# Two layers on one core: the seam between them rebuilt, and the first head's halves moved in layer 0's steps

**Profile.** One profiled execution on the slowest core, in us unless ns is written; L12 is line 12 of the kernel. 1 busy time (PEld: TensorE's weight loads), 2 busy tenths in 40 slices (PEclk: granted clock), 3 DMA queues, 4 the chain that ended last, 5 costly groups with the idle time before them and its releaser, 6 DMA issues.

```text
span 1194.5 us, 19758 instructions
## 1 busy us (share of the span) xinstructions
PE 1125.6 (94%) x6680; PEld 920.3 (77%) x6680; DVE 850.9 (71%) x2371; ACT 567.2 (47%) x1421; POOL 579.5 (49%) x435
## 2 busy tenths in 40 slices
PE   6997899998999999678999999999999999999998
PEld 5786777876877877557888888788888887888886
DVE  6976576766676666577686777676776777676777
ACT  4425455454545456153544535445545454454353
POOL 5766754453536352273733534627345436255241
PEclk9998999999999999889999999999999999999999
DMA  7257555526353431340200201102003002011021
GB/s 254 99 186 212 144 179 137 171 80 174 107 177 119 130 98 72 110 152 1 80 10 16 73 1 36 54 1 63 27 2 87 2 18 71 1 44 45 1 89 71
DMA packets 47619, 101.37 MB, mean 85 GB/s; under 512 B 6048, under 2 KB 14880, under 8 KB 47520
## 3 DMA queue, kind: packets, MB, share of 16 engines
q1 hardware_dynamic: 47520, 100.11, 27.6%
HBM read 85.40 MB, written 14.68 MB: 84 GB/s over the span
## 4 chain that ended last, share of the span: by engine, by line
PE 35%; DVE 8%; ACT 6%; POOL 3%; issue 3%; DMA 2%; SPq 0%; DVEq 0%; ACTq 0%; POOLq 0%
PE c_gp L147 8%; PE c_gp L149 8%; PE c_gp L148 8%; ACT c_pr L1505 4%; PE c_gp L1439 3%; DVE c_cross L1612 3%; POOL a_w_l L1774 2%; PE c_s_ps L1412 2%; PE c_t_ps L1429 2%; DVE c_p_l L1651 2%; DMA c_w_raw<-in_w 2%; PE c_gp L1443 1%; DVE c_q_rot L1619 1%; PE c_s_ps L147 1%; PE c_s_ps L149 1%
## 5 line engine op out<-in xcount | busy, mean ns | idle before, releaser
L147 PE MATMUL c_gp<-xnT_h,a_w_h 128*128 128x512 f32 x384 | 156.3, 407 | 6.8 <-DVE c_v_l L1623 5.0
L149 PE MATMUL c_gp<-xnT_h,a_w_l 128*128 128x512 f32 x384 | 152.8, 398 | 0.0
L148 PE MATMUL c_gp<-xnT_l,a_w_h 128*128 128x512 f32 x384 | 151.9, 396 | 0.0
L1505 ACT ACTIVATE c_pr<-c_pr,c_negm 128x128 f32<-128x128 f32 (+1 forms) x256 | 113.0, 443 | 40.4 <-DVE c_negm L1634 40.1
L1774 POOL TENSOR_TENSOR a_w_l<-c_w_raw,a_w_h 128x512 fp32r<-128x512 f32 x77 | 99.7, 1300 | 59.1 <-ACT a_w_h L1480 59.1
L794 ACT ACTIVATE a_pr<-a_pr,a_negm 128x128 f32<-128x128 f32 (+1 forms) x256 | 98.9, 449 | 57.3 <-DVE a_negm L943 57.3
L1785 POOL TENSOR_TENSOR c_q_rot<-c_q_rot,c_cross 128x512 f32<-128x512 f32 x64 | 82.9, 1296 | 85.4 <-DVE c_q_rot L1619 85.3
L1612 DVE TENSOR_TENSOR c_cross<-c_gp,c_sin 64x512 f32<-64x512 f32 x160 | 110.2, 689 | 7.1 <-PE c_gp L149 3.5
L949 DVE TENSOR_TENSOR a_pT_l<-a_t_ps,a_pT_h 128x384 f16<-128x384 f32 x128 | 71.2, 556 | 60.3 <-ACT a_pT_h L800 57.9
L147 PE MATMUL c_gp<-a_w_h,c_oT_h 128*128 128x512 f32 x256 | 104.6, 409 | 0.0
L1634 DVE CUSTOM_DVE_ANT_0 c_pr<-c_s_ps,c_causal 128x128 f32<-128x128 f32 (+1 forms) x256 | 73.9, 354 | 40.4 <-PE c_s_ps L1412 39.5
(11 more groups left out here) (185 smaller groups left out, 3116.4 us busy)
## 6 DMA issues: line engine op xcount, KB each, us to landing
c_w_raw<-in_w SPq DMA_DIRECT2D x77, 256.0 KB, 2.6
a_qT<-qs SPq DMA_DIRECT2D x64, 128.0 KB, 3.4
a_kT<-qs SPq DMA_DIRECT2D x64, 128.0 KB, 3.6
a_raw_z<-in_gu_z SPq DMA_DIRECT2D x14, 512.0 KB, 4.6
a_raw_w<-in_gu_w SPq DMA_DIRECT2D x14, 512.0 KB, 3.7
a_raw_s<-in_gu_s SPq DMA_DIRECT2D x14, 512.0 KB, 4.1
qs<-a_qs_h SPq DMA_DIRECT2D x16, 256.0 KB, 2.5
qs<-a_qs_l SPq DMA_DIRECT2D x16, 256.0 KB, 2.3
```

The source lines that it names most:

```text
L147: pe.matmul(out, lh, rh, start=(k == ks[0]), stop=False)
L148: pe.matmul(out, lh, rl, start=False, stop=False)
L149: last = pe.matmul(out, ll, rh, start=False, stop=(k == ks[-1]))
L1505: act.activation(pr[:, c, at], pr[:, c, at], ACT.Exp, bias=negm[:, s % 2, i:i + 1], scale=-1.0, accum_out=psum[:, s % 2, i:i + 1]).then_in ...
```

**Timings so far.**

| what | before |
|---|---|
| median of 3 executions (lowest to highest) | 1196.17 us (1193.28 to 1197.45) |
| profiled execution: its time, its span | 1196.6 us, 1194.5 us |
| PE, DVE, ACT, POOL busy, share of the span | 94%, 71%, 47%, 49% |
| PE busy in 110 to 200, 200 to 300, 300 to 400, 400 to 460 us | 81.35, 94.64, 96.50, 58.97 us |
| PE busy in 480 to 500, 500 to 520, 520 to 540 us | 11.57, 14.75, 14.97 us |
| granted clock in the same three stretches | 0.83, 0.83, 0.91 |
| low half of the turned probabilities, on DVE (L949) | 0.556 us, 128 times |
| a split's low half on POOL, 128 x 512 (L1774) | 1.300 us |
| PE waited for the last normalised attention output (L658 for L958) | 2.6 us |

**Computes.**

```python
x = L0_attn_hidden_states                      # (4, 256, 512)
xn = layernorm(x)
s = L0_attn(xn)   # q, k, v = clip(xn @ Wqkv.T); layer norm of q and k; 32 heads of 16; ALiBi, causal softmax; @ Wout.T
g = silu(L0_ffn(xn))   # dequantised 512x1792: (silu(xn @ gate) * (xn @ up)) @ down
x = x + s * g
xn = layernorm(x)
s = L1_attn(xn)   # tokens in sequences of 256; rope; 32 query heads of 128 on 8 key heads; causal; @ wo
g = silu(xn @ (alpha * sign(W)).T + bias)      # alpha = mean(|W|) of each output row
x = x + s * g
```

**Change tried.** In layer 0's steps, the copy of head 0's turned probabilities (`turned_hi(s - 1, 0)` on ACT, `turned_lo(s - 1, 0)` on DVE) moves from the second third of the step to a place between the two heads' exponentials, and behind the masks. At the seam, three more weight units of layer 1 are loaded and split within layer 0; the turns of the norm stand later in PE's plan; POOL makes the reciprocal deviation ahead of the sums; layer 1's first list, its loads and the orders of ACT, DVE and POOL there are rearranged. What it computes is the same. Of the diff, hunks that only renumber loads or move buffers are left out.

```diff
@@ -154,7 +154,7 @@
     return -(-at // 32) * 32
 
 
-NORM_TURNS = ((NS + 1, 2), (NS + 2, 0), (NS + 2, 1), (NS + 2, 2))
+NORM_TURNS = ((NS + 2, 0), (NS + 2, 1), (NS + 2, 2), (NS + 2, 2))
 
 
 def plan_layer0():
@@ -222,8 +222,9 @@
                 put_ffn(at)
             for piece in outs.get(at, ()):
                 put_other(at, piece)
-            if at in NORM_TURNS:
-                put_other(at, ("N", NORM_TURNS.index(at), 0, 0))
+            for t in range(4):
+                if at == NORM_TURNS[t]:
+                    put_other(at, ("N", t, 0, 0))
     assert n == len(ffn)
     return pe
 
@@ -294,10 +295,11 @@
         kT = [over(f"kT{i}", [P, 2, PAIRS, S], early_at + (i * 12 + 4) * S * 4, F32R) for i in range(2)]
         w_raw = over("w_raw", [P, WR, D], early_at)
         w1_h = over("w1_h", [P, NW, D], early_at, F32R)
-        pre_raw = over("pre_raw", [P, 3, D], early_at + 3 * D * 4)
+        pre_raw = [over(f"pre_raw{i}", [P, 3, D], early_at + (3 + 3 * i) * D * 4) for i in range(2)]
         st, mv, ve, rs = sb("st", [P, 2, 6]), sb("mv", [P, NT, 2]), sb("ve", [P, NT]), sb("rs", [P, NT])
         wo_h = sb("wo_h", [P, KT, D], F32R)
         wo_l = sb("wo_l", [P, KT, D], F32R)
+        xn1 = over("xn1", [P, 2, D], aligned(nc.sbuf_base))
         qs_h = sb("qs_h", [P, 2, 2 * S], F32R)
         lnv = sb("lnv", [P, 5, KT])
         qk_st, qk_mv, qk_ve, qk_rs, qk_nm = (sb("qk_st", [P, 4, 6]), sb("qk_mv", [P, 4, 2]), sb("qk_ve", [P, 4]),
...
@@ -584,7 +584,11 @@
                 if s == NS - 4:
                     sp.wait_ge(s_done, NS - 4)
                     for u in range(3):
-                        sp.dma_start(pre_raw[:, u, :], d["w1"][0, u, :, :]).then_inc(pre_loaded[u], 16)
+                        sp.dma_start(pre_raw[0][:, u, :], d["w1"][0, u, :, :]).then_inc(pre_loaded[u], 16)
+                if s == NS:
+                    sp.wait_ge(s_done, NS)
+                    for u in range(3, 6):
+                        sp.dma_start(pre_raw[1][:, u - 3, :], d["w1"][0, u, :, :]).then_inc(pre_loaded[u], 16)
                 if s == NS - 1:
                     sp.wait_ge(gp_full, full_no["U", NI - 1, 1])
                     sp.dma_start(x_in[:, :, :], d["x"][0:HALF, :].rearrange("(t p) n -> p t n", p=P)).then_inc(in_loaded[0], 16)
@@ -826,8 +830,11 @@
 
             def pre_hi(u):
                 act.wait_ge(pre_loaded[u], 16)
-                act.wait_ge(s_done, NS - 4)
-                act.copy(w1_h[:, u, :], pre_raw[:, u, :]).then_inc(c_w_hi, 1)
+                if u < 3:
+                    act.wait_ge(s_done, NS - 4)
+                else:
+                    act.wait_ge(c_w_lo, 3)
+                act.copy(w1_h[:, u, :], pre_raw[u // 3][:, u % 3, :]).then_inc(c_w_hi, 1)
 
             weight_hi(0)
             ln.act_hi(act, 0)
@@ -859,10 +866,11 @@
                     turned_hi(s - 2, 1)
                 if s < NS:
                     exps(s, 0)
+                if 0 <= s - 1 < NS:
+                    turned_hi(s - 1, 0)
+                if s < NS:
                     exps(s, 1)
                 for p in range(3):
-                    if p == 1 and 0 <= s - 1 < NS:
-                        turned_hi(s - 1, 0)
                     for it, half in late:
                         hidden_hi(it, half)
                     late = []
@@ -883,6 +891,8 @@
                         swish1(t)
                     if s == NS - 2:
                         pre_hi(p)
+                    if s == NS + 1:
+                        pre_hi(3 + p)
 
         @block.vector
         def _(dve):
...
@@ -1046,9 +1057,9 @@
                 if s == 0:
                     value_lo(B - 1, 0)
                     value_lo(B - 1, 1)
+                if 0 <= s - 1 < NS:
+                    turned_lo(s - 1, 0)
                 for p in range(3):
-                    if p == 1 and 0 <= s - 1 < NS:
-                        turned_lo(s - 1, 0)
                     if p == 2 and s % 4 == 1 and s >= 5:
                         normalise(s // 4 - 1)
                     for use in done[s][p]:
...
@@ -1170,16 +1183,17 @@
                     for op, j in DEQUANT.get(3 * s + p, ()):
                         if op != "sub":
                             dequant(pool, op, j)
+                    for t in STATS.get(3 * s + p, ()):
+                        ln1.pool_rstd(pool, t)
                     for t in WEIGH.get(3 * s + p, ()):
                         pool.wait_ge(weighed1, t + 1)
                         pool.wait_ge(in_loaded[0], 16)
                         pool.tensor_tensor(x_in[:, t, :], x_in[:, t, :], facc[:, t, :], ALU.add).then_inc(summed1, 1)
-                    for t in STATS.get(3 * s + p, ()):
-                        ln1.pool_rstd(pool, t)
-                    if s == NS - 1:
+                    if s == NS - 1 or s == NS + 1:
+                        u = p if s == NS - 1 else 3 + p
                         pool.wait_ge(deq_lo, len(JOBS))
-                        pool.wait_ge(c_w_hi, p + 1)
-                        pool.tensor_tensor(w1_l[:, p, :], pre_raw[:, p, :], w1_h[:, p, :].bitcast(F32),
+                        pool.wait_ge(c_w_hi, u + 1)
+                        pool.tensor_tensor(w1_l[:, u, :], pre_raw[u // 3][:, u % 3, :], w1_h[:, u, :].bitcast(F32),
                                            ALU.subtract).then_inc(c_w_lo, 1)
         return late_at, w1_h, w1_l
 
@@ -1249,8 +1263,8 @@
                 ORDER[J, p] = [("k", J + 1), ("q", J + 1, 0), "turn01", ("q", J + 1, 1), "turn2", gone[3], "pv", ("v", J + 1)]
             else:
                 ORDER[J, p] = [gone[3], ("f", 4), "turn01", ("f", 5), "turn2", ("f", 6), "pv", ("f", 7)]
-        ORDER[0, 0] = [("tv", 0), ("q", 0, 2), ("ln", 2), ("q", 0, 3), "turn01", ("f", 2), "turn2", ("ln", 3), ("f", 3), "pv", None]
-        FIRST = [("k", 0), ("q", 0, 0), ("q", 0, 1), ("alpha",), ("v", 0), ("ln", 0), ("f", 0), ("f", 1), ("ln", 1)]
+        ORDER[0, 0] = [("tv", 0), ("q", 0, 2), ("q", 0, 3), "turn01", ("ln", 2), ("f", 2), "turn2", ("ln", 3), ("f", 3), "pv", None]
+        FIRST = [("k", 0), ("q", 0, 0), ("q", 0, 1), ("v", 0), ("alpha",), ("ln", 0), ("f", 0), ("f", 1), ("ln", 1)]
         LAST = [("out", NJ - 1, t) for t in range(4)]
 
 
@@ -1316,24 +1330,21 @@
         def _(sp):
             def load(n):
                 g, u = LOADS[n]
-                if n >= 3 + RAW:
+                if n >= 6 + RAW:
                     sp.wait_ge(w_lo, n - RAW + 1)
-                sp.dma_start(w_raw[:, (n - 3) % RAW, :], d["w1"][g, u, :, :]).then_inc(raw_loaded[(n - 3) % RAW], 16)
+                sp.dma_start(w_raw[:, (n - 6) % RAW, :], d["w1"][g, u, :, :]).then_inc(raw_loaded[(n - 6) % RAW], 16)
 
             for dst, src in ((cos, d["cos"]), (sin, d["sin"])):
                 sp.dma_start(dst[:, :], src).then_inc(const_loaded, 16)
-            sp.dma_start(causal[:, :], d["causal"]).then_inc(causal_loaded, 16)
+            for k in range(KT):
+                sp.dma_start(bin_w[:, k, :], d["w_bin"][k * P:(k + 1) * P, :]).then_inc(bin_loaded[k], 16)
             sp.wait_ge(s_stored, 16 * 3 * SK)
             sp.dma_start(gate[:, 4:4 + SK, :], d["s0"][2, :, :, :]).then_inc(s4_loaded[0], 16)
             sp.dma_start(x4[:, :, :], d["x"][HALF:T, :].rearrange("(t p) n -> p t n", p=P)).then_inc(x4_loaded, 16)
-            load(3)
-            for k in range(KT):
-                sp.dma_start(bin_w[:, k, :], d["w_bin"][k * P:(k + 1) * P, :]).then_inc(bin_loaded[k], 16)
             sp.wait_ge(s_stored, 16 * 4 * SK)
             sp.dma_start(gate[:, 4 + SK:4 + 2 * SK, :], d["s0"][3, :, :, :]).then_inc(s4_loaded[1], 16)
-            load(4)
+            sp.dma_start(causal[:, :], d["causal"]).then_inc(causal_loaded, 16)
             sp.dma_start(bias[:, :], d["bias"].partition_broadcast(P)).then_inc(bias_loaded, 16)
-            load(5)
             for i in range(4):
                 sp.wait_ge(summed4, i + 1)
                 sp.dma_start(d["x1"][(4 + i) * P:(5 + i) * P, :], x4[:, i, :]).then_inc(x1_stored, 16)
...
@@ -1526,20 +1537,17 @@
                 act.activation(gate[:, t, :], gate[:, t, :], ACT.Silu).then_inc(gated, 1)
 
             rope_hi(("k", 0))
-            split((0, U_V))
             for k in range(KT):
                 act.wait_ge(bin_loaded[k], 16)
                 act.activation(size[:, k, :], bin_w[:, k, :], ACT.Abs).then_inc(sized, 1)
             rope_hi(("q", 0, 0))
+            value_copy(0)
             for k in range(KT):
                 act.activation(sign[:, k, :], bin_w[:, k, :], ACT.Sign).then_inc(signed, 1)
             rope_hi(("q", 0, 1))
             gp_in(act, ("alpha",))
             act.mul(alpha[:, :], held(("alpha",)), 1.0 / D).then_inc(alpha_set, 1)
-            value_copy(0)
             ln.act_hi(act, 0)
-            split((0, 4))
-            split((0, 5))
             ln.act_hi(act, 1)
             for s, (J, p) in enumerate(SLOTS):
                 todo = splits_in(J, p)
@@ -1547,10 +1555,11 @@
                 if p == 0:
```

(70 more changed lines are left out.)

**Outcome.** Run time went down by 1.0%.

The kernel with the change takes 1183.49 us (median of 4 runs, 1183.19 to 1186.04) against 1194.91 us for the kernel before: a ratio of 0.9899 with a 95% interval of 0.9883 to 0.9916, so it is faster by 1.0%, some 12 us. The forecast was 1173 us in a range of 1163 to 1184. The profiled execution took 1183.19 us, with a span of 1181.3.

What follows compares the result with a forecast made beforehand. PE was taken to bound layer 0's attention steps, idling only for low halves of probabilities. Steps, seam and clock summed as 1196 - 13 - 9 - 1 = 1173 us, range 1163 to 1184.

Steps and rivals of the forecast that it cites:

- 18.8 us of waits cut to 13: Layer 0's attention steps: moving head 0's copy and low half earlier removes 13 of 18.8 us of PE waits.
- 9 for the seam: Between layer 0's last steps and layer 1: reordered norms, sizes and projections, less added POOL work, together save 9 us.
- 1 for the clock: PE's clock, 0.83 between 480 and 520 us: fewer gaps should lift it, saving 1 us.
- with nothing behind them that is nearly as late: Layer 0's steps: waits vanish in full-speed steps where no other wait comes almost as late; condition for the 13 us.
- ACT and VectorE would wait for PE's turn ahead of the work that empties the four banks: Layer 0's steps: this delay of bank emptying is why only 13 of 18.8 us were counted as gain.
- The sizes for alpha: Seam: 4.5 us of PE waits go, with v's projection (2.8 us) ahead of alpha and bin_w loaded first.
- the 5.0 for v's low half: Seam: the last q projection, put ahead of ln 2, fills 2.8 of this 5.0 us PE wait.
- The norm's turns and the last attention output: Seam: rstd ahead of POOL's adds and turns behind the output take about 4 of 7.4 us of PE waits.
- The 2 us set against the three more weight halves on POOL: Seam: three more weight halves on POOL before the norms, 1.3 us each, cost plus 2 us.

Runs made afterwards that it cites:

- four pairs of traces: Step change put in with the seam as before, changed, changed with later subtraction, and changed with raw weights loaded once: 8.2 to 10.9 us off steps 0 to 63.

**Why the prediction was right in its direction and range, and too large in size.**

**The main cause.** The kernel became 12 us faster (ratio 0.9899, 0.9883 to 0.9916) because both parts take waits away from PE, which bounds it, and because PE spent less of its time at the lower clock. In the profiled executions its idle time fell by 6.6 us (68.9 to 62.3) and its busy time for the same 6680 matmuls by 6.6 (1125.6 to 1119.0). With the step change alone it took 1188.72 us against 1195.87, 7.2 less; with the seam alone 1187.92, 8.0 less. The step change ends the wait at the turn of head 1 in layer 0's steps: 18.6 us in 18 waits before, 1.5 in 1 after.

**How near it was.** The forecast was 1173 us, 23 less than before, in a range of 1163 to 1184. The gain was half of that, and 1183.49 lies only 0.5 us inside the range. The sum was made of 18.8 us of waits cut to 13, of 9 for the seam and of 1 for the clock; the waits came out far smaller and the shorter busy time larger, so that it stayed inside is luck.

**The step change: right mechanism, mis-sized term.** I expected 13 of the 18.8 us of waits between 110 and 480 us to go. The wait I named, of PE at head 1's turn for the low half of head 0, went, also with this change alone. I had put down all of the 18.8 us to it, but 2.4 us were for the low half of head 1. The step that failed was "with nothing behind them that is nearly as late". There was something: head 1's low half, at the head of VectorE's list of the next step. PE waited 2.4 us in 3 for it before and 17.3 in 16 after. Wherever VectorE's list runs behind, PE waits at the next turn instead. Of the added 14.9 us, the first twelve steps have 9.2, and there the change gained little: those steps took 78.9 us before and 78.2 after, the 51 behind them 292.2 and 284.5. VectorE is held there by others, in step 4 for 5.52 us by a tanh that waited for POOL. What is truly won are waits such as that of step 40, 0.60 us, where the step went from 5.04 to 4.29 us. From step 0 to step 63 the step change is worth 8.2 to 10.9 us in four pairs of traces, of which less waiting is 2.7 to 7.8 us and shorter busy time the rest.

**Why it came back was argued wrongly at first, too.** Raw weights looked like the culprit, since VectorE idled 16.6 us for their transfers after the change and 11.1 before. With these transfers left out but for the first, the step change was worth 7.6 us (1180.12 to 1172.50), as much as the 7.2 alone. From step 0 to step 63 it took off 8.4 us without the transfers and 8.2 with them. The transfers cost 9 us without the step change and 13 with it. With the subtraction planned one third of a step later it was worth 10.1 (1189.94 to 1179.81). The worth of the step change thus lies between 7 and 10 us in three pairs. On top of the seam with everything else as it is, it was 4.4 us by medians of separate sets of runs. Part of the spread lies behind the steps: from step 63 to the end the kernels with the step change took 1.1 to 2.9 us more than those without, in the four pairs of traces. The rest is open; each of the four carries some 2 us of uncertainty.

**The stated reason for the 13 was wrong.** I took off 5.8 us because ACT and VectorE would wait for PE's turn ahead of the work that empties the four banks. Between 90 and 463 us of the kernel after, PE waited 0.2 us in all for a bank that VectorE had not emptied.

**The seam: 9 us expected, plus 1 from the clock; 8.0 measured alone, about 5 on top of the step change** (1188.72 to 1183.49). In the traces from the last step to the end it is 5.2 us alone. Its terms:
- The sizes for alpha, 4.5 us, went, as said, and so did the 5.0 for v's low half. The forecast did not have what stood behind: 3.3 us for a norm tile in layer 1's first list, 1.1 for normalised probabilities, and 2.4 more for the low ones.
- The norm's turns and the last attention output cost 7.4 us before and 5.1 after: 2.3 gained where I expected 4. With the output divided sooner on VectorE the 5.1 us became 5.9 us of three waits, and the kernel took 1186.72 us, not less. VectorE was busy 9.6 of the 10 us from 470 to 480 us, and 9.5 with the output sooner, so its list as a whole binds there and not the place of one piece in it.
- The 2 us set against the three more weight halves on POOL can't be told apart in these runs.

**The parts do not add up.** With the step change alone PE reached step 63 11.1 us sooner than before (451.82 against 462.92 us), but the kernel ended only 8.2 sooner: the stretch behind took 734.5 us for 731.6. There the wait for alpha's sizes was 5.5 us instead of 4.5, and the granted clock 0.85 instead of 0.88 between 463 and 520 us. That a transfer or a norm that is late does not come sooner because PE does would explain the longer wait; no run tests it. The sum in the forecast simply added the parts.

**The clock: 1 us expected, more measured.** All four executions of the changed kernel had an average granted clock of 0.990 to 0.993, and the fourteen of the kernel before that ran beside the experiments 0.983 to 0.989. In the profiled pair it is 0.991 against 0.983. An estimate from these two: (1 - 0.983) x 1194.5 = 20.3 us of full-speed time were missing before and (1 - 0.991) x 1181.3 = 10.6 after, so the clock can be worth up to 9.7 us, if PE had work all the while; its busy time fell by 6.6. None of the fourteen has a lower clock than the profiled one, so this pair shows more than is usual.

The seam alone had 0.990 or 0.991 in all four executions and the step change alone 0.985 to 0.988, so the higher average goes mostly with the seam. In the steps the clock stood at the half level, 1.2 of 2.4 GHz, for 17 us before, for 7 after, and for 3 with the step change alone, where 7.7 of the 10.3 us gained in the steps are busy time. But the step change does not live on the clock: with the raw weights loaded once the clock hardly fell (0 us without the step change, 3 with it), and the steps became 8.4 us shorter all the same, 7.5 of them idle time. How much of the 12 us is the clock's is open: no run changed it alone.

**What to carry to other kernels.**

A wait that is removed by an earlier place in a list is worth its length only where the next wait on the same engine is not already nearly as late. Count the waits by which value they need, not by their line: here one line held two kinds, and its sum fell from 18.8 to 15.5 us while one kind vanished and the other grew sevenfold. Before blaming a transfer for a missing gain, take it out with and without the change: here both kernels got faster, by 13 and by 9 us, and most of that had nothing to do with the change. Compare the engine's busy time for the same instructions as well as its waits, since here half of the traced gain was in it.

**What the runs showed of the hardware.**

In the steps of the kernel before PE's clock fell four times, each time at or behind a wait of 2.0 to 2.5 us. Stretches of the kernel before (length, PE, weight loads, DVE, ACT, POOL busy, then granted clock, share and rate of DMA):

```profile
112.00:114.00 2.00, 0.00 (x0) 0.03 (x1) 1.69 (x2) 0.00 (x0) 0.00 (x0) 0.81 1.08 268
114.00:116.00 2.00, 1.99 (x7) 1.81 (x8) 0.57 (x2) 0.48 (x1) 0.00 (x0) 0.50 1.04 390
116.00:118.00 2.00, 2.00 (x6) 1.41 (x6) 1.09 (x8) 1.55 (x4) 0.31 (x1) 0.50 0.72 283
118.00:120.00 2.00, 2.00 (x8) 1.71 (x7) 1.25 (x2) 1.00 (x2) 2.00 (x1) 0.50 0.01 4
120.00:124.00 4.00, 4.00 (x36) 3.22 (x36) 0.61 (x2) 0.97 (x2) 3.92 (x4) 0.99 0.00 0
```

PE stood still for 2.49 us up to 114.0, and then worked at 0.50, which is 1.2 of 2.4 GHz, until about 120. In the kernel after, a wait of 3.40 us up to 121.3 was followed by 0.50 until about 125. With the step change alone, the same turn waited 3.23 us, up to 120.8, and there was no fall (stretches in and behind that wait):

```profile
118.00:120.00 2.00, 0.00 (x0) 0.00 (x0) 0.53 (x1) 0.97 (x2) 2.00 (x2) 1.00 0.00 0
120.00:122.00 2.00, 1.23 (x7) 1.13 (x8) 1.73 (x10) 1.14 (x4) 1.92 (x2) 1.00 0.00 0
122.00:124.00 2.00, 2.00 (x28) 1.60 (x28) 0.56 (x1) 0.78 (x3) 2.00 (x2) 1.00 0.77 256
```

So a wait of this length can cost the clock in one execution and not in another. At the seam of the kernel after, matmuls of 512 columns start 0.43 us apart at the half level (479.13 to 479.56 us) and 0.23 apart at the full one (484.13 to 484.36). The Trainium skill, in "TensorE: Matmul & The Clock Gate", section "Wait — 56ns, not 53.3ns?", has 426.7 ns and 215.7 ns from start to start for this size; the trace agrees at the half level and is some 7% above it at the full one.
